# Early gate and up units in attention's drain, query weights in halves, and another order of the first two steps

## The edit

The two units of gate and up weights that the feed-forward block split first, and two more, are now loaded and split in attention's steps 29 to 32, into the room of the query and value weights, which are done with by then. TensorE forms gate and up of unit 0 at the end of step 31, the gate of unit 1 in step 32 and its up in step 33, into the banks that the feed-forward part then reads; that part begins its first pass with unit 2, and its down products run two units behind in this pass. The raw weights of the first two down units are loaded in step 31. The query weights are centred, copied and split in two halves. In step 0 the exponentials and the first normalisation stand ahead of the context splits, and in step 1 the value product stands ahead of the first transposes. The reciprocal root of the first layer norm stands ahead of four context splits on GpSimd. The transposes of the last batch use only the two B banks.

```diff
@@ -42,6 +42,7 @@
 NT = TOK // P
 EPS = 1e-5
 FAR = 1e30
+EARLY = 4
 assert N0 == D and KC * GT >= 2 * KC * P
 assert N0 + (SH - 1) * SLOTS == TOK and XT_N * P == SLOTS and CT * B == P
 
...
@@ -97,7 +98,26 @@
         self.craw = ctx.enter_context(nc.sbuf_tensor("craw", [P, KC, GT], f32))
         self.unit = self.craw[:, :, :].rearrange("p k n -> p (k n)")[:, 0:2 * KC * P]
         self.tokens_in = ctx.enter_context(nc.semaphore("xt_in0"))
-        self.unit_in = ctx.enter_context(nc.semaphore("gu_in0"))
+        self.early = [Halves(ctx, nc, "wq_then_units", [P, KC, D]), Halves(ctx, nc, "wv_then_units", [P, KC, D])]
+        self.gu_in = [ctx.enter_context(nc.semaphore(f"gu_in{i}")) for i in range(EARLY)]
+        self.dn_in = [ctx.enter_context(nc.semaphore(f"dn_in{i}")) for i in range(2)]
+        self.dn_raw = [self.unit[:, i * D:(i + 1) * D] for i in range(2)]
+        self.gu_hi = ctx.enter_context(nc.semaphore("gu_hi_s"))
+        self.gu_lo = ctx.enter_context(nc.semaphore("gu_lo_s"))
+        self.gu_full = ctx.enter_context(nc.semaphore("gu_full"))
+        self.A = ctx.enter_context(nc.psum_tensor("psA", [P, KC, 512], f32))
+        self.B = [ctx.enter_context(nc.psum_tensor(f"psB{i}", [P, 512], f32)) for i in range(2)]
+        self.C = ctx.enter_context(nc.psum_tensor("psC", [P, 512], f32))
+        self.D = ctx.enter_context(nc.psum_tensor("psD", [P, 512], f32))
+        self.banks = [self.A[:, i, :] for i in range(KC)] + [b[:, :] for b in self.B + [self.C, self.D]]
+
+    def early_unit(self, side, f):
+        pair = self.early[f // 2]
+        return (pair.hi if side == "hi" else pair.lo)[:, f % 2 * 2:f % 2 * 2 + 2, :].rearrange("p k n -> p (k n)")
+
+
+def early_weights(f, which, k):
+    return slice(None), f % 2 * 2 + which, slice(k * P, (k + 1) * P)
 
 
 def attention(nc, t, handover):
...
@@ -155,6 +172,15 @@
             return m.rearrange("p k n -> p (k n)")
 
         x0raw = kT[1]
+
+        def half_q(side, i):
+            return side[:, i * (KC // 2):(i + 1) * (KC // 2), :]
+
+        def early_raw(f):
+            if f == 0:
+                return handover.unit
+            return flat(xin[:, :, :])[:, (f - 1) * 2 * D:f * 2 * D] if f < 3 else flat(kT[0][:, :, :])[:, 0:2 * D]
+
         spare = [flat(probs[:, :, :])[:, i * 2 * D:(i + 1) * 2 * D] for i in range(3)]
         stages = {("k", 0): spare[0], ("k", 1): spare[1],
                   ("v", 0): flat(pT_all[:, :, :])[:, 0:2 * D], ("v", 1): spare[2],
...
@@ -198,6 +224,10 @@
         def has(n):
             return 0 <= n < B
 
+        def early_unit_of(n):
+
+            return n - (B - 3) if 0 <= n - (B - 3) < EARLY else None
+
         def slot_of(c, j):
 
             return c // 2 * HH + j * (KC // 2) + c % 2
...
@@ -215,7 +245,7 @@
             turns = [("p", n - 1, c) for c in range(KC)] if has(n - 1) else []
             order += turns[0:2] + kq_now[0:1] + turns[2:4] + kq_now[1:]
         place = {use: k for k, use in enumerate(order)}
-        in_B = [use for use in order if use[0] == "kq" or use[2] < 2]
+        in_B = [use for use in order if use[0] == "kq" or use[2] < 2 or use[1] == B - 1]
         place_B = {use: k for k, use in enumerate(in_B)}
 
         def bank(*use):
...
@@ -407,16 +437,25 @@
                 if n == GB * (NG - 2) + 2:
                     sp.wait_ge(ctx_lo, B)
                     sp.wait_ge(xT_lo, B)
-                    sp.dma_start(handover.unit, t.wgu[0, :, 0, :]).then_inc(handover.unit_in, 16)
+                    sp.dma_start(handover.unit, t.wgu[0, :, 0, :]).then_inc(handover.gu_in[0], 16)
                     sp.wait_ge(B_full, full("kq", NG - 1, KC - 1))
                     for i in range(2):
                         sp.wait_ge(x2T_out[i], 32 * (N0 // P // 2))
                     for dst, src in ((handover.tokens.hi, t.x2T_hi), (handover.tokens.lo, t.x2T_lo)):
                         sp.dma_start(dst[:, :, :].bitcast(f32), src[:, :, 0:N0]).then_inc(handover.tokens_in, 16)
+                if n == B - GB:
+                    sp.wait_ge(ln1_stats, B)
+                    sp.wait_ge(S_full, B - GB)
+                    for i in range(1, EARLY):
+                        sp.dma_start(early_raw(i), t.wgu[0, :, i, :]).then_inc(handover.gu_in[i], 16)
                 if turned is not None:
                     store_turned(turned)
                 if v_tile(n) is not None:
                     place_values(v_tile(n))
+                if n == B - 1:
+                    sp.wait_ge(handover.gu_lo, 1)
+                    for i in range(2):
+                        sp.dma_start(handover.dn_raw[i], t.wdn[0, :, i, :]).then_inc(handover.dn_in[i], 16)
                 if n == B + 2:
                     store_logits(o_tile(n - 1))
 
...
@@ -498,9 +537,9 @@
                 ctx_lo0(m)
             for m in range(GB):
                 x_lo0(m)
+            rstd1(0)
             for m in range(GB, 2 * GB):
                 ctx_low(m)
-            rstd1(0)
 
             def step(n):
                 tile = o_tile(n)
...
@@ -508,11 +547,13 @@
                     normalise(n - 1, 1)
                 if tile is not None:
                     add_bias(tile)
+                if n == 0:
+                    normalise(n, 0)
                 for m in ctx_steps(n):
                     ctx_low(m)
                 for m in x_steps(n):
                     x_low(m)
-                if has(n):
+                if has(n) and n:
                     normalise(n, 0)
                 if tile is not None:
                     rstd2(tile)
...
@@ -572,8 +613,9 @@
             act.wait_ge(x0raw_in, 16)
             for m in range(GB):
                 copy(xT.hi[:, :, tokens(m)], x0raw[:, :, tokens(m)]).then_inc(xT_hi, 1)
-            act.wait_ge(wq_centred, 1)
-            copy(w["q"].hi[:, :, :], xin[:, :, :]).then_inc(wq_hi, 1)
+            for i in (0, 1):
+                act.wait_ge(wq_centred, i + 1)
+                copy(half_q(w["q"].hi, i), half_q(xin, i)).then_inc(wq_hi, 1)
             kq_copy(0, 2)
             kq_copy(0, 3)
             for i in (0, 1):
...
@@ -619,17 +661,30 @@
                 ge(act, lgT_out[tile % 2], 16 * (tile // 2))
                 copy(lgT[:, tile % 2, :], A[0:E, 3, 0:P]).then_inc(lgT_done, 1)
 
+            def unit_split(f):
+                act.wait_ge(handover.gu_in[f], 16)
+                if f < 2:
+                    act.wait_ge(B_full, full("kq", NG - 1, 2 * KC - 1))
+                else:
+                    act.wait_ge(V_full, NT)
+                copy(handover.early_unit("hi", f), early_raw(f)).then_inc(handover.gu_hi, 1)
+
             def step(n):
                 g, b = divmod(n, GB)
                 now = chunks_of(n)
                 turned, routed = o_tile(n - 1), o_tile(n - 2)
+                if early_unit_of(n) is not None:
+                    unit_split(early_unit_of(n))
+                if n == 0:
+                    exponentials(n, 0)
+                    exponentials(n, 1)
                 for m in ctx_steps(n):
                     ctx_high(m)
                 for m in x_steps(n):
                     x_high(m)
                 if turned is not None:
                     scale_x2(turned)
-                if has(n):
+                if has(n) and n:
                     exponentials(n, 0)
                     exponentials(n, 1)
                 for i in now[0:1]:
...
@@ -685,10 +740,12 @@
             w_low("k", 1)
             dve.wait_ge(wq_mean, 1)
 
-            nc.vector.tensor_tensor(xin[:, :, :], A[:, 0, :].unsqueeze(1).broadcast_to([P, KC, D]), xin[:, :, :],
-                                    ALU.subtract).then_inc(wq_centred, 1)
-            dve.wait_ge(wq_hi, 1)
-            low_part(nc.vector, w["q"].lo[:, :, :], xin[:, :, :], w["q"].hi[:, :, :]).then_inc(wq_lo, 1)
+            for i in (0, 1):
+                nc.vector.tensor_tensor(half_q(xin, i), A[:, 0, :].unsqueeze(1).broadcast_to([P, KC // 2, D]),
+                                        half_q(xin, i), ALU.subtract).then_inc(wq_centred, 1)
+            for i in (0, 1):
+                dve.wait_ge(wq_hi, i + 1)
+                low_part(nc.vector, half_q(w["q"].lo, i), half_q(xin, i), half_q(w["q"].hi, i)).then_inc(wq_lo, 1)
             for i in (0, 1):
                 w_low("v", i)
             for m in range(GB):
...
@@ -754,6 +811,11 @@
                 nc.vector.bn_stats(stats2[:, :], x2[:, m % 2, :]).then_inc(ln2_stats, 1)
                 dve.wait_ge(ln2_stats, m + 1)
                 nc.vector.bn_aggr(mv2[:, m % 2, :], stats2[:, :]).then_inc(ln2_mv, 1)
+
+            def unit_low(f):
+                dve.wait_ge(handover.gu_hi, f + 1)
+                low_part(nc.vector, handover.early_unit("lo", f), early_raw(f), handover.early_unit("hi", f))\
+                    .then_inc(handover.gu_lo, 1)
 
             def step(n):
                 tile, turned = o_tile(n), o_tile(n - 1)
...
@@ -792,6 +854,8 @@
                     x2T_low(turned)
                 if has(n + GB):
```

(101 more changed lines are left out.)

## What the kernel has to compute

```python
x = x + xattn(layernorm(x), ctx, ctx)      # q = Q @ WQ.T, k = ctx @ WK.T, v = ctx @ WV.T,
                                           # softmax(mask(q k / sqrt(32))) v, then @ Wfc.T + bfc
...
x = x + ffn(layernorm(x))                  # scores = softmax(logits); each expert takes its top 12 tokens of a batch
...
h = gelu(x_tok @ Wg.T) * (x_tok @ Wu.T)    # per expert: (h @ Wd.T) * weight, added to its tokens
...
shared = (gelu(hs @ Ws_g.T) * (hs @ Ws_u.T)) @ Ws_d.T
return out + shared
```

## Where the time went without the edit

| | |
|---|---|
| time, median of 3 runs | 1728.83 us (1725.96 to 1729.06) |
| profiled execution, its own time / span | 1731.73 / 1730.2 us |
| TensorE (PE) busy | 1680.1 us, 97% of the span |
| VectorE (DVE), ScalarE (ACT), GpSimd (POOL) busy | 832.9, 781.3, 453.3 us |
| granted TensorE clock, 20 to 30 us / 50 to 60 us | 0.83 / 0.66 |
| granted TensorE clock, 420 to 440 / 440 to 460 / 460 to 480 us | 0.74 / 0.91 / 0.66 |
| query weights: subtraction, copy, low half | 2.29, 1.92, 2.29 us |
| split of one gate and up unit: copy (ACT), low half (DVE) | 1.06, 1.23 us |

### One profiled run, no edit

The page is one execution under the profiler, slowest core; times in us unless marked ns, Lnnn a source line. Parts: engine busy times, 40 slices in busy tenths (PEclk is TensorE's granted clock), DMA queues, the critical chain, the costliest instruction groups (busy, mean ns, idle before and its releaser), DMA issues.

```text
span 1730.2 us, 29478 instructions
## 1 busy us (share of the span) xinstructions
PE 1680.1 (97%) x10896; PEld 1534.9 (89%) x10896; DVE 832.9 (48%) x1319; ACT 781.3 (45%) x2064; POOL 453.3 (26%) x516
## 2 busy tenths in 40 slices
PE   7999999998599999999999999999999999999997
PEld 6788888887488999999999999999999999999996
DVE  5567667766443421222355445454555454554541
ACT  4777777766432111111244444444444444444431
POOL 3456545543430320000101112221122222021111
PEclk9999999999799999999999999999999999999999
DMA  6355445444452140124244555554555554555521
GB/s 210 98 146 147 141 128 150 140 138 139 144 173 80 38 93 26 67 73 145 85 146 150 155 158 156 154 158 144 153 151 158 158 154 148 147 153 155 153 43 19
DMA packets 143389, 223.82 MB, mean 129 GB/s; under 512 B 40522, under 2 KB 78398, under 8 KB 143294
## 3 DMA queue, kind: packets, MB, share of 16 engines
q1 hardware_dynamic: 126494, 183.93, 34.1%
q0 software_dynamic: 16800, 38.60, 10.0%
HBM read 170.32 MB, written 45.60 MB: 125 GB/s over the span
## 4 chain that ended last, share of the span: by engine, by line
PE 71%; DVE 1%; ACT 1%; issue 0%; POOL 0%
PE psG L81 8%; PE psG L83 8%; PE psG L82 8%; PE psU L83 8%; PE psU L82 8%; PE psU L81 8%; PE psY L81 8%; PE psY L82 8%; PE psY L83 8%; PE psY L1276 1%; DVE h_lo L88 0%; DVE hg L1461 0%; ACT h_hi L1322 0%; ACT hg L1348 0%; POOL out L1192 0%
## 5 line engine op out<-in xcount | busy, mean ns | idle before, releaser
L1348 ACT ACTIVATE hg<-psG 128x384 f32<-128x384 f32 (+1 forms) x192 | 95.3, 496 | 599.1 <-PE psU L83 599.1
L1461 DVE TENSOR_TENSOR hg<-psU,hg 128x384 f32<-128x384 f32 (+1 forms) x192 | 108.2, 563 | 457.1 <-ACT hg L1348 457.1
L81 PE MATMUL psY<-dn_hi,h_hi 128*128 128x512 f32 x584 | 229.5, 393 | 1.8 <-DVE h_lo L88 1.8
L83 PE MATMUL psY<-dn_hi,h_lo 128*128 128x512 f32 x584 | 230.6, 395 | 0.0
L82 PE MATMUL psY<-dn_lo,h_hi 128*128 128x512 f32 x584 | 230.0, 394 | 0.0
L599 ACT ACTIVATE probs<-probs,peak 100x100 f32<-100x100 f32 x512 | 186.3, 367 | 49.5 <-DVE peak L728 49.4
L1178 POOL DMA_INDIRECT xg<-after_attention_normed,idx_gather x48 | 49.1, 1022 | 548.4 <-PE psY L1276 534.0
L88 DVE TENSOR_TENSOR gu_lo<-gu_raw,gu_hi 128x1024 fp32r<-128x1024 f32 x135 | 165.6, 1227 | 46.8 <-ACT gu_hi L1322 46.8
L88 DVE TENSOR_TENSOR h_lo<-hg,h_hi 128x384 fp32r<-128x384 f32 (+1 forms) x192 | 108.4, 564 | 121.9 <-ACT h_hi L1322 121.9
L1322 ACT ACTIVATE h_hi<-hg 128x384 fp32r<-128x384 f32 (+1 forms) x192 | 101.6, 529 | 128.4 <-DVE hg L1461 128.4
L483 POOL TENSOR_TENSOR probs<-probs,total 100x800 f32<-100x800 f32 x64 | 97.7, 1526 | 174.6 <-DVE total L733 174.6
(11 more groups left out here) (172 smaller groups left out, 3849.8 us busy)
## 6 DMA issues: line engine op xcount, KB each, us to landing
gu_raw<-in_wgu SPq DMA_DIRECT2D x135, 512.0 KB, 4.3
dn_raw<-in_wdn SPq DMA_DIRECT2D x136, 256.0 KB, 3.3
xin<-in_x SPq DMA_DIRECT2D x32, 200.0 KB
xres<-in_x SPq DMA_DIRECT2D x25, 256.0 KB, 3.6
after_attention<-x SPq DMA_DIRECT2D x25, 256.0 KB, 3.0
after_attention_normed<-xn SPq DMA_DIRECT2D x25, 256.0 KB, 2.7
normed_turned_hi<-x2T_hi SPq DMA_DIRECT2D x25, 256.0 KB, 2.7
normed_turned_lo<-x2T_lo SPq DMA_DIRECT2D x25, 256.0 KB, 2.9
```

Source lines behind the costliest of these rows:

```text
L81: nc.tensor.matmul(out, lhs.hi[li], rhs.hi[ri], start=first, stop=False)
L83: return nc.tensor.matmul(out, lhs.lo[li], rhs.hi[ri], start=False, stop=last)
L1348: nc.scalar.activation(hg[:, f % 2, 0:n], G[f % 2][:, 0:n], ACT.Gelu).then_inc(gelu_done, 1)
L1461: nc.vector.tensor_tensor(hg[:, f % 2, 0:n], U[f % 2][:, 0:n], hg[:, f % 2, 0:n], ALU.mult)\
```

## Measured

The edit saved 0.67% of the run time.

| | before | after |
|---|---|---|
| time, median | 1727.8 us (4 runs, 1725.96 to 1729.06) | 1716.45 us (4 runs, 1716.04 to 1718.57) |
| ratio | | 0.9933, 95% interval 0.9921 to 0.9945 |
| profiled execution, its own time / span | 1731.73 / 1730.2 us | 1718.57 / 1717.0 us |
| TensorE busy | 1680.1 us, 97% | 1674.5 us, 98% |
| granted clock, 440 to 460 us | 0.91 | 1.00 |

The account below looks back on a forecast made before the run. TensorE, busy for 97% of the span, was taken to bound the kernel, leaving only idle and half-speed time at both ends to win. 1728.8 us less 13.5 us (7.5 at the start, 6 at the end) gave 1715.3 us, range 1708 to 1722.

Parts of the forecast that it names:

- Faster: Whole kernel: faster by over 0.2%, given a chance of 0.93.
- the start: Attention's first steps: shorter query-weight wait, filled step 1 waits and a better clock gain 1.9 + 2.6 + 3 = 7.5 us.
- the end: Attention's last steps and the handover to feed-forward: four early gate or up products gain 10.7 - 5 + 2 - 1.5 = 6 us.
- The halved query weights: Kernel start: subtraction, copy and low part overlap in halves, so the last half is ready about 1.9 us earlier.
- The order of the first two steps: Ahead of step 1's transposes: the value product fills the gap and earlier exponentials shorten it, counted as 2.6 us.
- The clock at the start: 20 to 30 and 50 to 60 us: without idle gaps most clock losses return, at most 4 us, counted as 3.
- The drain: Attention's last steps: 10.7 us of products fill about 6 us of waits; the rest, near 5 us, lengthens it.
- the clock has a share: Attention's last steps: a better clock takes about 2 us off the lengthening.
- The wait between the two blocks: Between attention and feed-forward: the 7.0 us wait remains and becomes about 1.5 us longer, as the third unit waits.
- The way to end slower: Steps 29 to 32: early splits stretch the latency chain, clock stays low, handover wait doubles; about 1735 us, slower 0.03.

Follow-up runs that it names:

- The new start alone: The kernel before with only the halved query weights and the other order of steps 0 and 1: 1725.78 us against 1729.27 us, ratio 0.9979.
- the new end alone: The changed kernel with whole query weights and the old order of steps 0 and 1 put back: 1722.54 us against 1729.27 us, ratio 0.9956.

## Review

### Why the time was forecast well and two of its terms were not

The time of 1716.45 us came 1.2 us above the forecast of 1715.3 us. Faster was right, and so was the reason, that only what fills or shortens TensorE's idle time at the two ends counts. But the start was sized too high, 7.5 us for 3.6, and the end too low, 6 us for 7.6. That the time came so near is in part luck: the two misses cancel in part, and the kernel before had a median of 1727.8 us beside the change, 1.0 us below the 1728.8 us from which the forecast had started.

**Main cause.** 48 gate and up matmuls of the feed-forward block, 10.7 us of useful work at 90 matmuls in 20 us, were done in waits of attention's drain, the last steps in which only earlier batches are finished. From the scores of step 30 to the last router matmul that stretch grew from 43.29 us to only 45.47 us: idle time of TensorE took 6.2 us of the work (10.6 us idle before, 4.4 after), and a clock of 0.90 in place of 0.82 took 2.3 us. With the four units loaded and split early but multiplied in the feed-forward part, the kernel took 1723.88 us. By ratios to the kernel before (0.9971 and 0.9933) the products' place is worth 6.6 us of the 11.6 us, and by the traces 5.3 us. The new start alone gave 3.6 us (0.9979), the new end alone 7.6 us (0.9956), and within their intervals of about 2 us either way the two add up.

**The halved query weights, forecast at 1.9 us: right.** The wait fell from 2.3 to 0.5 us in every trace with the new start. From the start of the third key product to the scores of step 0 the old start took 18.88 us in the two traces in which the clock stayed up, and the new one 17.03 to 17.04 us in three, 1.85 us less. In two other traces of the old start a fall of the clock followed the long wait (0.83 from 20 to 30 us), and it took 20.44 and 20.43 us; the short wait was followed by none in three.

**The order of the first two steps, forecast to win 2.6 us of waits: wrong.** The step that failed is that the value product moves into the gap ahead of the transposes of step 1, which would then be gone. It did move there, but it needs its bank free, and the copy on ScalarE that frees it comes late. TensorE's waits from the scores of step 0 to those of step 2 sum to 3.1, 1.9 and 2.6 us in three traces with the new order, and to 2.6 to 3.5 us in four with the old one: some 0.4 us less on average. The new wait in the changed kernel, and ScalarE ahead of it (start, length, in brackets the idle time before):

```profile
45.48 0.54 ACT L569 ACTIVATE xT_hi<-craw 128x400 fp32r<-128x400 f32 x1 [0.92 <-DMA craw<-in_xT]
45.92 0.48 ACT L569 ACTIVATE kT<-psB 128x400 f32<-128x400 f32 x1
46.31 0.59 ACT L569 ACTIVATE vt<-psD 128x512 f32<-128x512 f32 x1
...
46.95 0.50 PE L82 MATMUL psD<-wv_then_units_hi,cT_hi 128*128 128x512 f32 x1 [1.44 <-ACT vt L569]
```

Ahead of that copy (`vt`) stands a token split (`xT_hi`) that waits for its load. In the three traces with the new order it waits 0.92, 1.10 and 1.72 us, and the value product waits 1.44, 1.62 and 2.26 us, 0.52 to 0.54 us longer each time. The loads of this kind are issued once the low parts of the first eight context slices are done, the last four of them on GpSimd. That is 2.9 us after the scores of step 0 begin in the new order, and 0.9 us before it in the old one. Part of this is that the scores come earlier; the other part is the reciprocal root, which now stands ahead of those four on GpSimd and waits for VectorE until 31.82 us. ScalarE copies the high parts from 29.77 us, and GpSimd starts the low parts at 33.16 us, 3.4 us later; in the second trace of the kernel before it is 0.6 us later (30.92 and 31.52 us). No run put the root back alone, so that its move brought the wait is read from the traces and not tested.

At an unbroken clock the two steps, from the scores of step 0 to those of step 2, took 21.93 us in one trace of the old order and 22.86 us in one of the new. Over all traces it is 23.96 us (four) and 23.24 us (three) on average, with more time at the lower clock in the old order; seven traces do not show whether the order makes the falls rarer.

**The clock at the start, counted at 3 us: mis-sized.** The falls of the granted clock behind the start's waits were to be won back. But one trace had been read as the kernel. A second trace of the unchanged kernel, with the same three waits, has 1.00 and 0.83 (20 to 30 and 50 to 60 us) where the first has 0.83 and 0.66, and reaches the scores of step 2 at 61.35 us in place of 63.54 us. With throwaway matmuls in those three waits and no useful work moved, the trace has 1.00 in both stretches and the kernel was 1.9 us faster (0.9989, interval 0.3 to 3.5 us), though that trace was 4.6 us ahead of the first trace of before at the scores of step 30. The Trainium skill, page "TensorE: Matmul & The Clock Gate", Part 1, says that the number of slow matmuls at a kernel's start varies from run to run of the same kernel. Here the falls behind waits in mid-kernel vary too: the same wait of 2.3 us was followed by 0.83 in two traces and by 1.00 in two. So the start came to 3.6 us and not 7.5; less 1.85 us for the query weights and 0.4 us for the waits of the order, that leaves some 1.3 us for the clock, an estimate from these numbers.

**The end, forecast at 6 us (6.2 us by its terms): 7.6 us.** Each term was near. The drain was to fill about 6 us of idle time and filled 6.2 us. It was to grow by 5 us less 2 us for a better clock, and grew by 2.2 us, with 2.3 us from the clock. That the clock has a share was right too: throwaway matmuls in the drain's waits shortened the same stretch by 3.0 us without any useful work (40.36 us in place of 43.29 and 43.40), and the kernel by 3.5 us. The wait between the two blocks was to grow by 1.5 us and grew from 6.95 us in the first trace of before, or 5.55 us in the second, to 7.28 us. These are the rows of it after, on ScalarE (start, length):

```profile
464.07 0.27 ACT L569 ACTIVATE lgT<-psA 16x128 f32<-16x128 f32 x1 [1.79 <-PE psA L84]
467.38 1.15 ACT L1422 ACTIVATE dn_hi<-craw 128x512 fp32r<-128x512 f32 x2 [3.05 <-PEq L125]
468.55 1.28 ACT L1446 ACT_TABLE_LOAD   x1
469.84 0.60 ACT L1446 ACTIVATE hg<-psA 128x512 f32<-128x512 f32 x1
```

The block's first work starts at 467.38 us, and the first matmul at 471.31 us, 3.93 us later; before it was 2.47 us (470.74 to 473.21). So the part that was forecast, with the two down splits, the table load, the gelu and the multiplication in it, grew by 1.46 us. The other part, from the last router matmul to the block's start, was 4.48 us in the first trace of before, 3.08 us in its second and 3.35 us after. The Trainium skill, page "ScalarE: Activation LUTs", section "What ACT_TABLE_LOAD costs", gives about 1283 ns for a table load, and the row's 1.28 us agrees. It adds a drain of about 1380 ns at each switch; here the gelu starts at 469.84 us, right behind the load, so this trace shows none.

**The way to end slower**, a stretched chain in the last steps by the early splits, did not come: scores of steps 30 and 31 are 12.31 us apart after and 12.44 us before.

### What to carry to other kernels

Look for the next stage's work in the waits of the last stage's drain: 10.7 us of work lengthened this drain by 2.2 us, while having the operands ready early gained less by itself, 1.4 us by the timing and not clear of its noise. Before a product is moved into a wait, look at what frees its own bank, where that stands in the other engine's queue, and which load that queue waits for. Take a second trace of the unchanged kernel before a fall of the clock is counted as gain.
